# Layer 3's attention with two sequences in flight, PSUM split by parity, and more context buffers

## The edit

The hardware loops of layer 3's attention are written out. Scores, probabilities turned, context sum and output of sequence b use banks 4 * (b % 2) to 4 * (b % 2) + 3. There are three buffers for the turned context and four for the natural one, in memory that earlier stages have left; three turned and four natural contexts are asked for ahead of the first use. Query columns are read in place instead of being copied to q3c. TensorE issues, for each b, the context sum of b - 1, the transposes of b, the output product of b - 1 and the scores of b + 1. Maxima, exps and signals go by halves; the copies of turned probabilities are shared between DVE (eight chunks) and ACT (four). The product qe3 is issued ahead of the projections of sequences 4 to 7. The statistics tile has two sets of columns.

```diff
+        turned3 = [early[:, 0:S2], ctxT[:, 0:S2], xkT[:, 0:S2]]
+        natural3 = [ctxk[:, 0:NCH, :]] + [
+            w.rearrange("p (c d) -> p c d", c=NCH)
+            for w in (qeff[:, :, :].rearrange("p h q -> p (h q)")[:, 0:NCH * D], M[:, 0:NCH * D], mB[:, 0:NCH * D])]
...
+            def load_turned3(b):
+                sp.dma_start(turned3[b % 3], A["ctxT"][b]).then_inc(sem(f"a3_turned_loaded_{b % 3}"), 16)
+
+            def load_natural3(b):
+                load_keys(b, natural3[b % 4], f"a3_natural_loaded_{b % 4}")
+
+            sp.wait_ge(sem("a2_keys_used"), B - 2)
+            load_turned3(0)
             sp.wait_ge(sem("a2_keys_used"), B - 1)
-            sp.dma_start(ctxT[:, 0:S2], A["ctxT"][0]).then_inc(sem("a3_context_loaded"), 16)
+            load_turned3(1)
             sp.wait_ge(sem("a2_keys_used"), B)
-            load_keys(0)
+            load_natural3(0)
+            load_natural3(1)
+            load_turned3(2)
             sp.wait_ge(sem("stages_by_dve"), STEP["arena_free_for_experts"])
+            load_natural3(2)
+            load_natural3(3)
             sp.dma_start(w3a, A["e_W1"]).then_inc(sem("experts_loaded"), 16)
             sp.dma_start(w3b, A["e_W2"]).then_inc(sem("experts_loaded"), 16)
-            with sp.Fori(1, B) as b:
-                sp.wait_ge(sem("a3_scores"), b)
-                sp.dma_start(ctxT[:, 0:S2], A["ctxT"][b]).then_inc(sem("a3_context_loaded"), 16)
-                sp.wait_ge(sem("a3_ctx_used"), b)
-                load_keys(b)
-
-            sp.wait_ge(sem("a3_scores"), B)
-            sp.dma_start(ctxT[:, 0:S2], A["ctxT"][0]).then_inc(sem("a3_context_loaded"), 16)
+            for b in range(3, B):
+                sp.wait_ge(sem("a3_scores"), 2 * (b - 2))
+                load_turned3(b)
+                if b + 1 < B:
+                    sp.wait_ge(sem("a3_ctx_used"), b - 2)
+                    load_natural3(b + 1)
+
...
+                if bb == 4:
+                    pe.wait_ge(sem("stages_by_act"), STEP["q3T_ready"])
+                    for half in range(2):
+                        m = mm(bank(half, D, HALF), W["k3T"][:, :], q3T[:, half * HALF:(half + 1) * HALF])
+                    m.then_inc(sem("qe3_psum"), 1)
                 if bb >= 4:
                     pe.wait_ge(sem("qkv3_ready"), bb - 3)
                 mm(bank(4 + bb % 4, T, 3 * D), xnT[:, bb * T:(bb + 1) * T], W["qkv3"][:, :]
                    ).then_inc(sem("qkv3_psum"), 1)
-            pe.wait_ge(sem("stages_by_act"), STEP["q3T_ready"])
-            for half in range(2):
-                m = mm(bank(half, D, HALF), W["k3T"][:, :], q3T[:, half * HALF:(half + 1) * HALF])
-            m.then_inc(sem("qe3_psum"), 1)
-            pe.wait_ge(sem("stages_by_dve"), STEP["layer3_setup"])
+
+            def bank3(b, i, parts, cols):
+                return bank(4 * (b % 2) + i, parts, cols)
 
             def scores3(b):
-
-                pe.wait_ge(sem("a3_context_loaded"), 16 * b + 16)
-                pe.wait_ge(sem("a3_query_placed"), b + 1)
+                pe.wait_ge(sem(f"a3_turned_loaded_{b % 3}"), 16 * (b // 3 + 1))
                 for i in range(4):
-                    m = mm(bank(i, T, KQ), q3c[:, :], ctxT[:, i * KQ:(i + 1) * KQ])
-                m.then_inc(sem("a3_scores"), 1)
-
+                    if i == 3 and b >= 2:
+                        pe.wait_ge(sem("a3_output_taken"), b - 1)
+                    m = mm(bank3(b, i, T, KQ), qe3[:, b * T:(b + 1) * T], turned3[b % 3][:, i * KQ:(i + 1) * KQ])
+                    if i % 2 == 1:
+                        m.then_inc(sem("a3_scores"), 1)
+
+            def turn3(b):
+                for c in range(NCH):
+                    if c == 0:
+                        pe.wait_ge(sem("a3_exp"), 2 * b + 1)
+                    if c == 2 * KQ // CK:
+                        pe.wait_ge(sem("a3_exp"), 2 * b + 2)
+                    m = pe.transpose(bank3(b, c // 4, ROWS[c], BANK)[:, (c % 4) * T:(c % 4 + 1) * T],
+                                     P1[:, c * CK:c * CK + ROWS[c]], ident[0:T, 0:T])
+                    if c in (7, NCH - 1):
+                        m.then_inc(sem("a3_turned"), 1)
+
+            def context3(b):
+                pe.wait_ge(sem("a3_turned_by_dve"), b + 1)
+                pe.wait_ge(sem("a3_turned_by_act"), b + 1)
+                pe.wait_ge(sem(f"a3_natural_loaded_{b % 4}"), 32 * (b // 4 + 1))
+                for c in range(NCH):
+                    m = mm(bank3(b, 3, D, T), natural3[b % 4][0:ROWS[c], c, :], PT3[0:ROWS[c], c, :],
+                           start=c == 0, stop=c == NCH - 1)
+                m.then_inc(sem("a3_ctx_used"), 1)
+
+            def output3(b):
+                pe.wait_ge(sem("a3_context_copied"), b + 1)
+                mm(bank3(b, 3, T, 2 * D)[:, D:2 * D], AT3[:, :], W["qkv3"][:, 2 * D:3 * D]).then_inc(sem("a3_output"), 1)
+
+            pe.wait_ge(sem("stages_by_act"), STEP["qe3_ready"])
             scores3(0)
-            with pe.Fori(0, B) as b:
-
-                pe.wait_ge(sem("a3_exp"), b + 1)
-                pe.wait_ge(sem("a3_turned_copied"), b + 1)
-                for c in range(NCH):
-                    m = pe.transpose(bank(4 + c // 4, ROWS[c], BANK)[:, (c % 4) * T:(c % 4 + 1) * T],
-                                     P1[:, c * CK:c * CK + ROWS[c]], ident[0:T, 0:T])
-                m.then_inc(sem("a3_turned"), 1)
-
-                scores3(b + 1)
-                pe.wait_ge(sem("a3_turned_copied"), b + 2)
-                pe.wait_ge(sem("ctx_keys_loaded"), 32 * b + 32)
-                pe.wait_ge(sem("a3_output_taken"), b + 1)
-                for c in range(NCH):
-                    m = mm(bank(7, D, T), ctxk[0:ROWS[c], c, :], PT3[0:ROWS[c], c, :], start=c == 0, stop=c == NCH - 1)
-                m.then_inc(sem("a3_ctx_used"), 1)
-                pe.wait_ge(sem("a3_context_copied"), b + 1)
-                mm(bank(7, T, D), AT3[:, :], W["qkv3"][:, 2 * D:3 * D]).then_inc(sem("a3_output"), 1)
+            pe.wait_ge(sem("qkv3_ready"), B)
+            scores3(1)
+            turn3(0)
+            for b in range(1, B):
+                context3(b - 1)
+                turn3(b)
+                output3(b - 1)
+                if b + 1 < B:
+                    scores3(b + 1)
+            context3(B - 1)
+            output3(B - 1)
 
...
-            with act.Fori(0, B) as b:
+            def exp3(b):
+                at = 32 + 32 * (b % 2)
                 act.wait_ge(sem("a3_shift_ready"), b + 1)
-                act.activation(st3[:, 36:37], st3[:, 35:36], ACT.Exp)
                 for half in range(2):
-                    i = act.activation(P1[:, half * 2 * KQ:(half + 1) * 2 * KQ].rearrange("p (a k) -> p a k", a=2),
-                                       slot(half, T, KQ), ACT.Exp, bias=st3[:, 34:35],
-                                       accum_out=st3[:, 37 + half:38 + half])
-                i.then_inc(sem("a3_exp"), 1)
+                    act.activation(P1[:, half * 2 * KQ:(half + 1) * 2 * KQ].rearrange("p (a k) -> p a k", a=2),
+                                   slot(2 * (b % 2) + half, T, KQ), ACT.Exp, bias=st3[:, at + 2:at + 3],
+                                   accum_out=st3[:, at + 5 + half:at + 6 + half]).then_inc(sem("a3_exp"), 1)
+                act.activation(st3[:, at + 4:at + 5], st3[:, at + 3:at + 4], ACT.Exp).then_inc(sem("a3_own_exp"), 1)
+
+            def copy_context3(b):
                 act.wait_ge(sem("a3_ctx_used"), b + 1)
-                act.copy(AT3[:, :], bank(7, D, T)).then_inc(sem("a3_context_copied"), 1)
+                act.copy(AT3[:, :], bank(4 * (b % 2) + 3, D, T)).then_inc(sem("a3_context_copied"), 1)
+
+            exp3(0)
+            for b in range(B):
+                if b > 0:
+                    copy_context3(b - 1)
+                act.wait_ge(sem("a3_turned"), 2 * b + 2)
+                act.copy(PT3[0:CK, 8:11, :].rearrange("p c q -> p (c q)"), bank(4 * (b % 2) + 2, CK, 3 * T))
+                act.copy(PT3[0:LAST, 11, :], bank(4 * (b % 2) + 2, LAST, 4 * T)[:, 3 * T:4 * T]
+                         ).then_inc(sem("a3_turned_by_act"), 1)
+                if b + 1 < B:
+                    exp3(b + 1)
+            copy_context3(B - 1)
...
-            def shift3(b, step):
-
-                dve.tensor_copy(st3[:, 32:33], st3[:, bass.ds(b, 1)])
-                step(dve.tensor_copy(st3[:, 33:34], st3[:, bass.ds(b + 8, 1)]))
-                dve.wait_ge(sem("a3_scores"), b + 1)
-                step(dve.tensor_reduce(st3[:, 40:44], psum[0:T, 0:4, 0:KQ], AX.X, ALU.max))
-                step(dve.tensor_reduce(st3[:, 44:45], st3[:, 40:44], AX.X, ALU.max))
-                step(dve.scalar_tensor_tensor(out=st3[:, 45:46], in0=st3[:, 44:45], scalar=st3[:, 33:34],
-                                              in1=st3[:, 32:33], op0=ALU.add, op1=ALU.max))
-                dve.tensor_tensor(st3[:, 34:35], st3[:, 33:34], st3[:, 45:46], ALU.subtract)
```

(84 more changed lines are left out.)

## What the kernel has to compute

```python
def _L3_xattn_ref(hidden_states, external_embeddings, Wq, bq, Wk, bk, Wv, bv):
    q = hidden_states @ Wq + bq
    k_tok = hidden_states @ Wk + bk
    v_tok = hidden_states @ Wv + bv
    k_ext = external_embeddings @ Wk + bk
    v_ext = external_embeddings @ Wv + bv
    s_self = jnp.einsum('bsh,bsh->bs', q, k_tok)[..., None]
    s_ext = jnp.einsum('bsh,beh->bse', q, k_ext)
    scores = jnp.concatenate([s_self, s_ext], axis=-1)
    probs = jax.nn.softmax(scores, axis=-1)
    ctx = probs[..., :1] * v_tok + jnp.einsum('bse,beh->bsh', probs[..., 1:], v_ext)
    return ctx

x = x + jnp.tanh(g_xattn[3]) * _L3_xattn_ref(_layernorm(x, axis=-1), ctx_1024, ...)
```

## Baseline

| | |
|---|---|
| time, median of 3 runs | 2519.0 us (2517.67 to 2521.19) |
| the profiled execution | 2519.06 us |
| its span in the profile | 2517.3 us |
| mean granted TensorE clock | 0.898 |
| busy: PE / DVE / ACT / POOL | 85% / 63% / 48% / 23% |
| chain that ended last, by engine | PE 56%, DVE 24%, ACT 6%, issue 6%, DMA 4% |
| DMA, mean over the span | 34 GB/s |

### Profiler output for the unedited kernel

The page is one execution under the profiler, slowest core; times in us unless marked ns, Lnnn a source line. Parts: engine busy times, 40 slices in busy tenths (PEclk is TensorE's granted clock), DMA queues, the critical chain, the costliest instruction groups (busy, mean ns, idle before and its releaser), DMA issues.

```text
span 2517.3 us, 44654 instructions
## 1 busy us (share of the span) xinstructions
PE 2134.3 (85%) x18344; PEld 1345.1 (53%) x18344; DVE 1575.5 (63%) x2366; ACT 1200.6 (48%) x2291; POOL 567.4 (23%) x202
## 2 busy tenths in 40 slices
PE   4799988988899984489999999999999996455488
PEld 2466656665566652245555555555555554334366
DVE  6566666667677746487777868686867573643421
ACT  1354553555455551174757575756566651111133
POOL 1100011011010001263535344444443310000000
PEclk6799999999899995599999999999999997576689
DMA  5454532433345403000000000000000000122100
GB/s 86 69 80 76 73 51 37 66 54 54 53 66 77 58 5 85 0 1 1 13 1 13 1 13 1 13 1 13 1 1 1 13 1 13 64 62 70 47 1 7
DMA packets 100208, 84.33 MB, mean 34 GB/s; under 512 B 43233, under 2 KB 95330, under 8 KB 99626
## 3 DMA queue, kind: packets, MB, share of 16 engines
q1 hardware_dynamic: 99146, 81.39, 19.1%
q10 hardware_dynamic: 864, 0.15, 0.1%
HBM read 41.78 MB, written 0.41 MB: 17 GB/s over the span
## 4 chain that ended last, share of the span: by engine, by line
PE 56%; DVE 24%; ACT 6%; issue 6%; DMA 4%; POOL 2%; SPq 1%; DVEq 0%; ACTq 0%; POOLq 0%
PE psum L641 54%; DVE M L2035 6%; DVE n L1965 4%; DMA ctxT<-in_ctxT 3%; DVE arena L1765 2%; ACT arena L1359 2%; DVE arena L2020 2%; POOL rk L1510 1%; ACT arena L1258 1%; ACT arena L1208 1%; DVE stat L2046 1%; DVE arena L1760 1%; DVE M L2054 1%; DVE n L1966 1%; PE psum L780 1%
## 5 line engine op out<-in xcount | busy, mean ns | idle before, releaser
L1258 ACT ACTIVATE arena<-psum 121x800 f32<-121x800 f32 (+2 forms) x400 | 334.8, 838 | 353.2 <-PE psum L641 349.3
L1510 POOL TENSOR_TENSOR rk<-n,exponents 121x16 f32<-121x16 f32 (+1 forms) x112 | 346.8, 3096 | 502.9 <-DVEq L1967 502.7
L1359 ACT ACTIVATE arena<-psum,rk 121x100 f32<-121x100 f32 (+2 forms) x1248 | 310.4, 362 | 71.3 <-POOL rk L1510 52.4
L1760 DVE CUSTOM_DVE_ANT_0 arena<-psum,arena 100x722 bf16<-100x722 f32 x256 | 225.1, 907 | 139.2 <-PE psum L641 134.2
L641 PE MATMUL psum<-qeff,xkT 128*121 128x400 f32 (+2 forms) x832 | 299.7, 503 | 5.8 <-DVEq L2025 5.6
L1765 DVE TENSOR_REDUCE arena<-psum 100x1 f32<-100x722 f32 x256 | 225.1, 905 | 113.4 <-PE psum L641 111.0
L641 PE MATMUL psum<-arena 121*9 121x100 f32 (+3 forms) x6928 | 286.4, 259 | 7.4 <-ACT arena L1435 4.8
L641 PEld LDWEIGHTS psum<-qeff,xkT 128*121 128x121 f32 (+2 forms) x832 | 149.6, 183 | 158.7 <-issue 115.4
L641 PE MATMUL psum<-late,xkT 128*121 128x512 f32 (+2 forms) x448 | 229.0, 637 | 6.3 <-DVEq L2025 3.1
L641 PEld LDWEIGHTS psum<-arena 121*9 121x9 f32 (+3 forms) x6928 | 182.2, 97 | 67.0 <-ACT arena L1435 9.3
L1384 ACT ACTIVATE arena<-arena,kbias 121x1600 f32<-121x1600 f32 (+1 forms) x88 | 142.8, 1627 | 131.1 <-DVE arena L2069 129.5
(11 more groups left out here) (449 smaller groups left out, 3186.4 us busy)
## 6 DMA issues: line engine op xcount, KB each, us to landing
ctxT<-in_ctxT SPq DMA_DIRECT2D x23, 722.0 KB, 5.6
arena<-arena SPq DMA_DIRECT2D x48, 181.5 KB, 5.8
late<-arena SPq DMA_DIRECT2D x48, 181.5 KB, 6.4
arena<-arena SPq DMA_DIRECT2D x48, 179.5 KB, 7.5
late<-arena SPq DMA_DIRECT2D x48, 179.5 KB, 7.1
ctxk<-in_ctx SPq DMA_DIRECT2D x11, 665.5 KB
arena<-in_e_W SPq DMA_DIRECT2D x2, 2048.0 KB, 10.6
ctxT<-in_ctx SPq DMA_DIRECT2D x3, 665.5 KB
```

Of the source, the lines that this page charges most:

```text
L1258: act.activation(P3[0:r, d % PROBS, :].rearrange("p (a k) -> p a k", a=2), slot(s, r, GROUP), ACT.Exp).then_inc(ring.emptied["act"], 1)
L1359: i = act.activation(S_all[0:r, c, h * T:(h + 1) * T], bank(2 * s + k // 4, r, GROUP)[:, (k % 4) * T:(k % 4 + 1) * T], ACT.Copy, scale=rk[ ...
L1510: pool.tensor_tensor(rk[0:r, at, :], n2[0:r, at, :], exponents[0:r, 0, :], ALU.pow).then_inc(sem("a2_norms_inverted"), 1)
L1760: i = dve.tensor_tensor_reduce(masked[:, n % 2, :, :], slot(s, T, KQ), mask_rows[:, k0:k0 + 2 * KQ].rearrange("p (a k) -> p a k", a=2), 1. ...
```

## On the chip

Run time went down by 3.4%.

The kernel takes 2434.3 us, median of 4 runs (2430.06 to 2437.4), against 2518.34 us before in runs on the same chip: a ratio of 0.9659, 95% interval 0.9642 to 0.9676, some 84 us saved. The profiled execution took 2432.14 us, its span 2430.3 us, its mean granted clock 0.91.

A forecast was written before the change was run, and what follows sets the result against it. Before, no engine bound layer 3's attention; one sequence in flight made latencies add up. 151.5 - (68 + 7.5 + 9 - 5) gave 72 us saved, so 2447 us, with 2437 to 2465 holding 8 times in 10.

The forecast's parts named there:

- the sum's form: Layer 3's attention: seven periods 68 us, last tail 7.5, ramp 9, less 5 for the earlier start, taken from 151.5 us.
- a saving of 72 us in layer 3: Layer 3's attention: 151.5 us before, less the new sum (68 + 7.5 + 9 - 5), gives 72 us saved.
- The first turning: Layer 3's start: 9 us for the ramp into it and out, with first scores about 5 us earlier through qe3.
- The last sequence's tail: End of layer 3's attention: the last sequence's remaining work after seven periods, put at 7.5 us.
- The DMA engines were to have room: Layer 3's attention: a pair of context transfers keeps DMA busy about 5.6 us, less than a new period.
- The path: New period: output product, DVE operations, maxima, half an exp, turning, 8.7 us; TensorE alone 8.5 us, nearly the same.
- the size of the new period: Layer 3, per sequence at the full clock: 8.7 us reckoned, 9.7 us allowed; 14 us if the clock stays low.
- The turning's 2.75 us: New period's last step: transposing one sequence's probabilities on TensorE takes 2.75 us, ending at 8.7 us.
- the four output operations: Start of the new period: output product and four DVE operations end about 2.3 us after the previous turning.
- the allowance: New period in layer 3: 9.7 us allowed where the steps ended at 8.7 us.
- latencies that add up: Layer 3 before, one sequence in flight: 4.8 us transfer wait, then max, exp behind 1.28 us table load, turning, copies.
- The rival to the other side: Layer 3: prefetch runs into 4 MB expert weights, sequences still take 18 us or more, 2525 us; slower given 0.01.

## Looking back

### Why the prediction was right in direction and short in size

**The main cause.** Before the change each sequence's period of 18 to 19 us was a loop through one transfer: context sum done, natural context and then turned context asked for, 9.4 us to landing, scores, context sum. Prefetch took that loop away. With the prefetch and the loops written out, and the order of computation left as it was, the kernel took 2458.84 us, 57 us less than before, of 84 in all. (Writing out the loops alone changed nothing: 2516.83 us against 2515.59.) The new order of computation is worth the rest, but only behind the prefetch: with the new order and single buffers, the turned context still asked for behind the natural one, the kernel took 2508.83 us, 7 to 9 us saved. What the order adds on top of the prefetch is read from layer 3's stretch, from its first transposes to the end of its attention (112.0 to 88.7 us): 23.3 us. Of these, 15.7 lie in seven shorter periods (74.2 to 58.5 us between the first and the last turning, which is the transposing of one sequence's probabilities), and 2.8 in the last sequence. The other 4.8 lie before the first turning: about 4.0 because TensorE computes the folded queries ahead of the last four projections, so that the first maxima start sooner, and 0.9 because the turning starts on half of the exp.

**What held.** Forecast were 2447 us, within 2437 to 2465; measured are 2434.3. Faster was right, and the sum's form too: seven periods, a ramp and a tail. Forecast was a saving of 72 us in layer 3; the traces show 80.8. The first turning was forecast for 4 us after the time at which the scores had started before (9 us of ramp less 5 of the earlier start); counted from layer 3's first transposes it came within 0.3 us of that. The last sequence's tail was put at 7.5 us (7.9). The DMA engines were to have room: their share is 0.58 to 0.73 in the steady periods with transfers, and no wait for a transfer stands in the chain. The path was right as well, DVE and ACT with TensorE close behind.

**The step that failed** is the size of the new period: "half an exp at 5.9, the next turning of 2.75 us at 8.7", and then "I allow 9.7 us." The period is 8.05 us in the steady state and 58.5 us for seven, not 68: this one term is 9.5 us off, and takes the time, 2434.3 us, out at the lower end of the range, 2437. Two things are in it.

- The turning's 2.75 us is a length at the low clock. The scores, put at 4.8 us at the low clock, were halved for the full one; the turning wasn't. At a granted clock of 1.00 it takes 1.82 us, with a short wait for the second half of the exp in it, and 1.50 us in a kernel where both halves are ready. That is 0.9 us of each period.
- 1.0 us was added on top of a period already worked out as 8.7, for what the rows might hide. From the end of a turning the first half exp ends after 6.08 us, where 5.9 had been reckoned (the four output operations end at 2.66 and not 2.3). So the estimate itself was good to 0.2 us, and the allowance had nothing to pay for. Only the three of seven periods that have a low clock in them cost anything more, 0.6 to 0.9 us each.

With 1.82 us in the sum and no allowance, seven periods of 7.8 us are 55 us, and 2434 us would have come out. That this is the measured time would have been partly luck: the seven periods took 58.5 us, and the measured saving of 84 us has some 3 us in it that layer 3's 80.8 don't.

**A step that was wrong without harm.** Before was described as latencies that add up: the wait for the transfer, then maxima, exp behind a table load, turning. They don't add up; the last three ran beside the transfer. With the loops written out, which takes the table loads away, the time didn't change (ratio 0.9975 to 1.0013). And the 4.8 us that TensorE waited were not what the transfer cost: with the prefetch alone a period is 10.40 us, where the steady ones before were 18.0 to 19.4. Nearly half of the gain didn't even need the buffers. The load of the turned context stood in the sync engine's queue behind the wait for the context sum and behind the load of the natural context; issued ahead of both, with single buffers kept, the kernel took 2478.67 us, 40 us saved, and the turned context landed 4.1 to 4.7 us after its issue instead of 8.8 to 9.6. So about half of the 9.4 us to landing came from the load ahead. The sum came out near in spite of this, because it built the new stage from its own parts and never subtracted a wait from the old one.

**The rival to the other side**, context transfers one sequence late behind the expert weights, didn't happen: the first wait is for the exp, and the weights' 4 MB, asked for at 2195.5 and 2199.2 us and 12.6 us (median) in landing, were there before the first turning at 2217.4.

**What the clock gave.** Mean granted clock in a period went from 0.62 to 1.00 in four periods of seven, scores from 4.2 to 5.1 us in the steady periods down to 2.60. It rose together with the shorter gaps; no run changed the one without the other. An estimate for the prefetch alone (clock 0.84): its scores took 3.5 to 4.5 us, 4.0 in the mean for 4.8 before, and eight times that difference is 6 of the 57 us.

**What stays open.** No run joined the new order of computation, or the written-out loops, with single buffers and the turned context asked for first. So it isn't shown how much of the 84 us three and four buffers are needed for.

### What to carry to other kernels

Look for the loop that closes over one period, from a buffer's last reader over the issue of its reload, the landing and back to that reader; if its parts sum to the period, everything else is beside it, and neither a shorter chain nor a shorter visible wait says what it costs. Check what stands ahead of a load in its issuing queue: a wait meant for another buffer, and that buffer's load, were worth 40 us here, where all the buffers together gave 57. Don't take the time to landing in a busy period as the transfer's own. Put all durations of a sum at the clock that the new schedule will have, and keep an allowance out of the central value unless a row shows what it would pay for.

### What the runs showed of the hardware

A table load costs 1.28 us and hardly more. In the kernel before, ACT's copy ends at 2310.79 and the next exp starts at 2312.13, 1.34 us later; with the loops written out the exp starts without a gap. The Trainium skill, "ScalarE: Activation LUTs", section "What ACT_TABLE_LOAD costs", gives about 1283 ns for the load, which the rows bear out (eight in layer 3's attention, each 1283 ns), and adds about 1380 ns of drain to every switch to a different set. No such time shows here, where one load serves every pass once the loop is written out. Nor does it at a load between a gelu and an exp: in the run with the order of issue changed the gelu ends at 2361.06 and the exp starts at 2362.37, 1.31 us later. A load in every pass of a loop that holds only copies and exps was unexpected; in the written-out body one load stands ahead of the first exp and none in the passes. The Trainium skill's page "ScalarE activation tables: per-element evaluation and per-set limits" says, under "Table sets in the compiler and the runtime", that table loads are placed block by block; the rows agree, with one load per pass of the loop.

The low clock showed up at busy times also. In the window at 2217.4 us TensorE was busy 7.91 of 8.60 us at a granted clock of 0.50; before it, it had idled 4.5 us. And once, at about 2260.8 us, the clock fell under the scores (4.17 us for 2.60, granted clock 0.50 from 2261 to 2264) after some 30 us at 1.00, with idle times of only 0.92 us before the turnings. In the one run with three products more on TensorE, whose idle times were 0.26 us, the clock stayed at 1.00 from 2239.9 us to the last turning. Why it fell is open.

The time from a load's issue to its landing depended on what was issued ahead of it: the 722 KB of the turned context took 8.8 to 9.6 us right behind the load of the natural context and 4.1 to 4.7 us ahead of it. In the kernel after they take 9.0 to 10.6 us again in the steady periods, and nothing waits for them.
